# Stacked query and key rows at a step of seven partitions instead of eight, with two expert units moved

## The edit

The stacked rows stand at a step of seven partitions: row `d` of slot `n` on partition `n + 7 d`, 0 to 111. The two rows of minus the maximum move to partitions 112 and 113. The key tile is filled with bf16 ones by one memset (bit pattern 0x3F803F80), where it was filled with zeros and then given ones on two partitions; rows from 114 on are ones on the key side and zeros on the query side. Of the 14 expert units behind `project_v`, two move: one behind `router_pick`, one behind `turn_norm`.

```diff
+STEP = 7
+NEG_AT = AD * STEP
...
-            ("norm_stats", 2), ("router_pick", 1), ("turn_norm", 2), ("project_qk", 0),
-            ("project_rel", 1), ("project_v", 14)]
+            ("norm_stats", 2), ("router_pick", 2), ("turn_norm", 3), ("project_qk", 0),
+            ("project_rel", 1), ("project_v", 12)]
...
-                            st[NEG + n:P:G8].rearrange("p h t -> p (h t)"),
+                            st[n:NEG_AT:STEP].rearrange("p h t -> p (h t)"),
                             d_parts[base + order[n]].rearrange("(d g) m t -> d (g m t)", d=AD)
...
-                sp.dma_start(q_st[0:NEG], d_zero).then_inc(stacked.sem, 16)
+                sp.dma_start(q_st[NEG_AT:NEG_AT + NEG], d_zero).then_inc(stacked.sem, 16)
...
-                sp.dma_start(q_st[0:NEG, half * AH // 2:(half + 1) * AH // 2], d_neg[half]
+                sp.dma_start(q_st[NEG_AT:NEG_AT + NEG, half * AH // 2:(half + 1) * AH // 2], d_neg[half]
...
-                    for st in (k_st, q_st):
-                        nc.gpsimd.memset(st[:].rearrange("p h t -> p (h t)").bitcast(F32), 0.0
+
+                    ones = float(np.frombuffer(np.uint32(0x3F803F80).tobytes(), np.float32)[0])
+                    for st, value in ((k_st, ones), (q_st, 0.0)):
+                        nc.gpsimd.memset(st[:].rearrange("p h t -> p (h t)").bitcast(F32), value
                                          ).then_inc(pool_consts, 1)
                     pool.wait_ge(pool_consts, 7)
-                    nc.gpsimd.memset(k_st[0:NEG], 1.0).then_inc(pool_consts, 1)
-                    pool.wait_ge(pool_consts, 8)
```

More of the change, by code:

```diff
@@ L592, in project_rel @@
                 else:
-                    sp.wait_ge(pool_consts, 8)
-                sp.dma_start(q_st[0:NEG], d_zero).then_inc(stacked.sem, 16)
+                    sp.wait_ge(pool_consts, 7)
+                sp.dma_start(q_st[NEG_AT:NEG_AT + NEG], d_zero).then_inc(stacked.sem, 16)
                 sp.wait_ge(q_out.sem, q_out.at(b, 3))
@@ L775, in maxima @@
                     if not later(b):
-                        pe.wait_ge(pool_consts, 8)
+                        pe.wait_ge(pool_consts, 7)
                     pe.wait_ge(stacked.sem, stacked.at(b, 2 * SLOTS + 1))
@@ L1492, in attend @@
                         nc.gpsimd.memset(pads, 0.0).then_inc(pool_consts, 1)
-                    pool.wait_ge(pool_consts, 10)
+                    pool.wait_ge(pool_consts, 9)
                 for c in range(P // BL):
```

## What the kernel has to compute

```python
attn_weights = jnp.einsum('btd,bsd->bts', q, k)
rel_logits = jnp.einsum('btd,md->btm', q, rel_k[0])
attn_weights = attn_weights + _rel_to_abs(rel_logits)
attn_probs = jax.nn.softmax(attn_weights, axis=-1)
...
gate = jnp.einsum('btd,edi->beti', x, Wg)
up = jnp.einsum('btd,edi->beti', x, Wu)
h = jax.nn.silu(gate) * up
e_out = jnp.einsum('beti,eid->betd', h, Wd)
```

## The kernel as it stood

| what | value |
|---|---|
| median of 3 runs | 1242.13 us (1239.32 to 1243.36) |
| span of the profiled execution | 1241.0 us |
| PE busy | 1023.4 us, 82% |
| DVE busy | 751.7 us, 61% |
| share of the chain that ended last: DMA `k_st<-d_parts` | 6% |
| share of that chain: issue of the stacking copies (SPq L573) | 4% |
| PE L790 waited for DMA `k_st<-d_parts` | 28.1 us in 8 waits, longest 18.3 us (the first round) |
| PE L666 waited for DVE `scratch` L1127 | 28.4 us in 9 waits |
| `q_st<-d_parts`, `k_st<-d_parts` | 48 issues each, 192 KB each |

### Its profile

One profiled execution on the slowest core, in us unless ns is written; L12 is line 12 of the kernel. 1 busy time (PEld: TensorE's weight loads), 2 busy tenths in 40 slices (PEclk: granted clock), 3 DMA queues, 4 the chain that ended last, 5 costly groups with the idle time before them and its releaser, 6 DMA issues.

```text
span 1241.0 us, 16784 instructions
## 1 busy us (share of the span) xinstructions
PE 1023.4 (82%) x5668; PEld 745.0 (60%) x5668; DVE 751.7 (61%) x1605; ACT 451.2 (36%) x651; POOL 242.6 (20%) x262
## 2 busy tenths in 40 slices
PE   5446689879898898878898798888898888987798
PEld 4221378628785477636786287745786277762687
DVE  5466364865568556774648655675658746486443
ACT  1134313472235522453134723355124631247211
POOL 4258120040200311031200402013200312004000
PEclk9677799989999999999999999999999899998899
DMA  5394206302081203602062111802044020620100
GB/s 159 120 232 145 40 5 177 62 10 57 6 211 30 39 18 89 148 10 52 4 180 59 31 34 35 202 10 39 18 146 92 10 52 5 180 60 14 40 1 13
DMA packets 96962, 87.87 MB, mean 71 GB/s; under 512 B 67281, under 2 KB 85074, under 8 KB 95090
## 3 DMA queue, kind: packets, MB, share of 16 engines
q1 hardware_dynamic: 96524, 86.24, 28.2%
q0 software_dynamic: 384, 1.05, 0.3%
HBM read 60.35 MB, written 26.92 MB: 70 GB/s over the span
## 4 chain that ended last, share of the span: by engine, by line
PE 34%; issue 23%; DVE 19%; DMA 9%; SPq 5%; ACT 5%; POOL 4%; POOLq 0%; DVEq 0%; ACTq 0%
PE S L924 10%; DMA k_st<-d_parts 6%; DVE maxima L1233 5%; PE S L945 5%; SPq L573 4%; PE S L855 4%; PE S L838 4%; DVE S L1254 3%; PE S L790 3%; PE S L750 3%; ACT scratch L1045 3%; DVE res L1387 2%; PE S L666 1%; DMA txt_row<-in_L_txt_W_E,txt_idx 1%; DMA w_d<-in_L_ffn_Wg 1%
## 5 line engine op out<-in xcount | busy, mean ns | idle before, releaser
L1506 POOL TENSOR_TENSOR bands<-scratch,one 64x432 f32<-64x432 f32 x128 | 119.2, 931 | 529.0 <-ACT scratch L1045 523.4
L1082 ACT ACTIVATE silu<-S 128x384 f32<-128x384 f32 x128 | 62.9, 491 | 371.4 <-PE S L924 260.2
L1233 DVE TENSOR_REDUCE maxima<-S 128x2 f32<-128x768 f32 x192 | 172.7, 951 | 27.3 <-PE S L798 26.2
L945 PE MATMUL S<-w_d,hT 128*128 128x256 f32 x768 | 182.7, 382 | 1.5 <-DVE hT L1375 0.7
L1254 DVE TENSOR_TENSOR S<-S,bands 64x144 f32<-64x144 f32 x384 | 154.4, 402 | 48.1 <-PE S L838 37.5
L1045 ACT ACTIVATE scratch<-S 128x768 f32<-128x768 f32 x192 | 155.4, 811 | 60.4 <-DVE S L1254 45.1
L790 PE MATMUL S<-k_st,q_st 128*128 128x384 bf16 x384 | 102.7, 334 | 65.3 <-DVE maxima L1233 37.1
L945 PEld LDWEIGHTS S<-w_d,hT 128*128 128x128 f32 x768 | 142.4, 190 | 21.7 <-issue 2.3
L1375 DVE TENSOR_TENSOR hT<-silu,S 128x384 f32<-128x384 f32 x128 | 70.7, 552 | 118.6 <-PE S L924 96.9
L838 PE MATMUL S<-q_st,k_st 128*128 128x384 bf16 x384 | 99.9, 360 | 41.7 <-ACT scratch L1045 37.9
L838 PEld LDWEIGHTS S<-q_st,k_st 128*128 128x128 bf16 x384 | 25.8, 100 | 135.3 <-ACT scratch L1045 99.4
(11 more groups left out here) (167 smaller groups left out, 1510.7 us busy)
## 6 DMA issues: line engine op xcount, KB each, us to landing
bands<-d_band_s SPq DMA_DIRECT2D x16, 864.0 KB, 8.8
scratch<-d_band_t SPq DMA_DIRECT2D x8, 1632.0 KB, 8.2
d_parts<-scratch SPq DMA_DIRECT2D x48, 192.0 KB, 1.9
q_st<-d_parts SPq DMA_DIRECT2D x48, 192.0 KB
k_st<-d_parts SPq DMA_DIRECT2D x48, 192.0 KB
d_band_w<-bands SPq DMA_DIRECT2D x32, 240.0 KB, 3.8
out<-scratch SPq DMA_DIRECT2D x8, 384.0 KB, 2.6
x_in<-in_x SPq DMA_DIRECT2D x8, 256.0 KB, 3.3
```

Of the source, the lines that this page charges most:

```text
L945: mm = pe.matmul(D[:, i // 2, (i % 2) * E:(i % 2 + 1) * E], hT[:, (FT * e + m) % 3, i * P:(i + 1) * P], w_d[:, e, m, :], start=(m == 0), s ...
L1233: dve.tensor_reduce(dst, S[:, c0:c0 + 2, PAD:PAD + T], AX, ALU.max).then_inc(max_done.sem, 1)
L1506: nc.gpsimd.tensor_tensor(bands[rows, :, :, 2 * pair:2 * pair + 2].rearrange("p i w h -> p h i w"), win, one[rows].unsqueeze(2).unsqueeze( ...
```

## Forecast, written ahead of the run

TensorE was taken as the limit, with the stacking copies beside it. A gain of 1.7 us a round, 12 us in seven rounds, plus 3 us in the first made 15 us: 1228 us, range 1219 to 1239 us.

## On the chip

Run time went up by 1.7%.

| | median | range | runs |
|---|---|---|---|
| before | 1240.75 us | 1239.32 to 1243.36 | 4 |
| after | 1263.92 us | 1252.87 to 1266.22 | 4 |

The change makes the kernel slower: the ratio is 1.0167, with a 95% interval of 1.0137 to 1.0196. The profiled execution of after has a span of 1260.0 us against 1241.0 us. The four executions of after lie 13.4 us apart and those of before 4.0 us, but that says little of the change: thirty later executions of the kernel before, beside the experiments, lay between 1235.1 and 1248.1 us.

A forecast was written before the change was run, and what follows sets the result against it.

The forecast's parts named there:

- What bounds the kernel there: Fourth round, turning to first score product: TensorE is the limit, idle only 1.05 us, waiting for the key rows.
- The start of the copies: Behind the turning: the third unit starts the query projection, and so the copies, about 1.5 us later in all.
- The step that failed: Stacking copies: at the band copy's rate, a step of seven could put key rows in place some 4 us sooner.
- the thought: Twelve stacking copies: the step of eight partitions slows them, not the bytes; 181 to 215 GB/s against the band copy's 413.
- The 0.6 us won ahead of the turning: Unit of 1.1 us fits 2.05 us of TensorE idle time; accumulation of 0.48 us drawn ahead leaves about 0.6 us won.
- The 3 us in the first round: First round, no expert units to hide behind: 3 us expected back from its 18.3 us wait.
- The way to a slower end: Stacking copies' rate comes from 12 KB rows, not partitions: key rows 1.5 us later against 0.6 won, about 1248 us.
- The constant writes at the start: Constant writes happen once and cost nothing here.

## Afterwards

### Why the prediction was wrong

The main cause of the slower time is one expert unit (a piece of matmul work of about 1.06 us on TensorE) that now stands between the turning, the transpose of the normalised rows, and the query projection. TensorE waits for the stacked key rows in every round, so what counts is when the query and key projections start, since the split, the writes, the stacking copies and the band copy all follow on them. One more unit there delays the projection by 1.06 us, from 2.82 to 3.88 us after the turning. With that unit alone moved the kernel took 1258.07 us, a ratio of 1.0154 (1.0110 to 1.0197); with both units moved and the old step of eight, 1256.32 us, 1.0139 (1.0093 to 1.0185); the whole change gave 1.0167. Taking one unit out of this place instead gave 0.9960 (0.9937 to 0.9984).

The delay itself, 1.06 us in seven rounds, is 7.4 us, less than half of the 17.5 us that the unit cost by the medians. The rest is in no trace, as the profiled execution of that run was its fastest. It goes along with a lower clock: the kernel before was granted 0.952 in the mean of thirty executions, the run with that unit alone moved got 0.936 to 0.949, the whole change 0.942 to 0.948. An estimate from these: twice the missing share times the span is the time at half clock, 118 us before and 140 us after in the mean, and 22 us more at half clock cost at most 11 of the 23 us that the change cost. That the longer waits bring the clock down is likely from the traces, but no run holds the one and changes the other.

Point by point:

- **What bounds the kernel there.** The prediction said that TensorE has no idle time between the turning and the first product except its wait for the key rows. That held: in rounds 1 to 7 of both kernels (the first round counted as 0) TensorE has no other idle time there.
- **The start of the copies.** It said the moved units start the copies about 1.5 us later in all. Right: 0.39 us by the accumulation on VectorE drawn ahead of the normalisation and 1.06 us by the unit, 1.45 us.
- **The step that failed: that with a step of seven partitions the key rows could be in place some 4 us sooner.** It took the rate of the band copy, 413 GB/s, for what the stacking copies would reach. (Its sum also has the key copies of before take about 5 us; 1.18 MB at its own 181 to 215 GB/s would be 5.5 to 6.5 us, and in the trace 5.4 us lie between the last band landing and the last key landing of the fourth round.) With the step of seven alone the first product followed the first query copy after 16.3 us in the best round and 19.8 us in the worst, 18.2 us in the mean, against 17.9 us before. Even the best round is only 1.2 us sooner than the usual 17.5 us of before, and the mean is no gain; the kernel took 1250.5 us with it, a ratio of 1.0070 (1.0036 to 1.0104). With no gain from the copies, nothing hid the 1.45 us of delay.
- **Why the copies gained nothing.** Half of the thought was right. The median packet of 12,288 bytes (a query or key row) took 0.88 to 0.90 us in most rounds of before and 0.67 to 0.74 us in after, about 13.8 GB/s and 17 to 18 GB/s for one DMA engine; so the partitions do change the rate. But 4352-byte packets of the band copy took 0.17 us, 26 GB/s, in both, so the rows stayed the slower kind. And a faster row did not make the last landing sooner, as the product waits for the last of the sixteen engines. In the third round of the change one engine ended its band rows 5.1 us after the others. Such late engines are not new: at a step of eight the last band landing came later than 13 us after the first query copy in 7 of 40 rounds of five traces (two of them in the kernel before, 13.2 and 15.5 us, against 11.8 to 12.1 us in its other rounds). At a step of seven it did so in 11 of 16 rounds of two traces. Holding the key copies until the band copy had landed took the latest band landings away but not the spread of the first product (18.0 to 20.4 us after the first query copy), and cost more than it saved, 1260.42 us.
- **Which partitions share a way in.** The Trainium skill, SBUF — State Buffer, section "Door 1: The DMA port swizzle", says that two bit fields of the partition number choose one of 16 ports. Worked out from its formula, an estimate: sixteen rows at a step of eight meet 8 ports, two rows to each, and sixteen rows at a step of seven meet 14 or 15. The shorter packets (0.67 to 0.74 us against 0.88 to 0.90) agree with it in direction. Why more engines are late at a step of seven was not shown; that they meet at shared ports is a guess.
- **The 0.6 us won ahead of the turning.** The prediction put the other moved unit into an idle gap of TensorE there, which did fall from 2.05 to 1.38 us. But it was counted as a gain, and it is none while TensorE waits for the key rows afterwards: with that unit alone moved the kernel took 1246.35 us, a ratio of 1.0039 (1.0013 to 1.0064), slower, as the turning comes 0.4 us later in each round.
- **The 3 us in the first round.** The prediction expected them back from the 18.3 us that TensorE waits for the key rows there. None came: the wait was 18.3 us with the step of seven alone and 20.4 us in the whole change.
- **The way to a slower end** that the prediction named (the copies not faster, key rows 1.5 us later against 0.6 us won, 1248 us) has the right place and too small a size: the 0.6 us do not count, the step of seven itself costs 0.7%, and the clock fell. Its condition did not come true as it was put either: the rows did get faster with the partitions, and the last landing did not.
- **The constant writes at the start** were expected to cost nothing. With them and the step of seven alone, the first query copy was issued at 57.02 us, as before.

### What to carry to other kernels

Where an engine waits for a transfer at the end of a stretch, filler work of that engine is free only behind the step that the transfer depends on; ahead of it every microsecond of filler beyond the gap is at least a microsecond of the end. Filling an idle gap of the bounding engine wins nothing if the engine idles again later for something else. And a faster packet is not a faster landing: a chain of copies ends with its slowest DMA engine, so look at the spread of the landings over the rounds, and measure a new layout alone before other steps are moved to meet its expected gain.

### What the runs showed of the hardware

A long wait for the key rows goes with a lower clock of TensorE. Among rounds 1 to 7 of all eight traces there are 20 in which it waited 3 us or more, and in 19 of them the granted clock fell to half (1.2 instead of 2.4 GHz) in the wait or soon after. It also did so in some rounds with waits of 1.9 to 2.9 us. Two stretches of 2 us from the fifth round of the run with both units moved and the step of eight, where TensorE had waited 3.29 us:

```profile
659.00:661.00 2.00, 1.92 (x9) 1.25 (x10) 0.84 (x1) 0.00 (x0) 0.00 (x0) 0.50 0.39 38
661.00:663.00 2.00, 2.00 (x6) 1.29 (x7) 1.77 (x4) 0.00 (x0) 0.00 (x0) 0.50 0.35 37
```

and from the same place of the kernel before, where it had waited 1.19 us:

```profile
650.00:652.00 2.00, 2.00 (x15) 1.48 (x16) 1.40 (x2) 0.00 (x0) 0.00 (x0) 1.00 0.32 32
652.00:654.00 2.00, 1.92 (x14) 1.34 (x12) 2.00 (x5) 0.50 (x2) 0.00 (x0) 1.00 0.36 48
```

The third value from the end is the granted clock; with it the matmuls in a stretch in which TensorE is nearly always busy fall from 15 and 14 to 9 and 6. From the first query copy to 30 us behind the first product, summed over rounds 1 to 7, the clock was at half for 0 us in before and for 27 us in after (20 us with both units moved at the step of eight, 0 us with one unit less). Over the whole execution the difference is smaller, 129 us at half in before and 146 us in after, since before has such stretches in other places. After the wait of 7.14 us in the third round of after, the next query copy came 129.4 us after the product; after the short waits of 1.6 and 1.8 us it came after 127.9 and 127.0 us. The Trainium skill, TensorE: Matmul & The Clock Gate, "Part 1: The HAM clock gate", has the clock follow the engine's recent activity between these two levels; the trace agrees.

The second surprise is the scatter of the landings within one execution. With the step of eight the first product follows the first query copy after 17.4 to 17.7 us in rounds 1 to 5 of before, and after 18.1 and 19.2 us in rounds 6 and 7, where the last band landing was late. With the step of seven and the units moved, the same copies of the same bytes take from 16.0 to 21.5 us.
